# Full-width operands, one expert less of lead and fewer fillers in a five-stage transformer block, with its first loads on two queues

## The edit

x and rows4 are loaded from ScalarE's queue, ahead of its first table load; SyncE's queue begins with zT. In mixture 1 the product of the last expert on VectorE is split into two halves, and its down product waits for them one by one. Three fillers in the attention are removed. In mixture 2 the lead is 2 experts instead of 3 (and with it 4 buffers of hidden values instead of 5), and the gates, their transpose and mb2 are 128 wide or high, padded with zeros by two GpSimd memsets.

```diff
@@ -54,7 +54,7 @@
 
 
 
-AHEAD = 3
+AHEAD = 2
 SHARED_FROM = 5
 B2_AT = 9
 STRIPS = (4, 5, 6, 3)
@@ -102,7 +102,7 @@
         norms, ncol = packed("norms", NORMS)
         zT = sb("zT", [P, B, S])
         z = sb("z", [P, B, 2, D])
-        mb2 = sb("mb2", [NE1, D])
+        mb2 = sb("mb2", [P, D])
         w0 = sb("w0", [P, NE0, 3 * FF0])
         w1 = sb("w1", [P, NE1, 2 * FF1])
 
@@ -128,8 +128,8 @@
         shl, ge, gsel = sb("shl", [P, NE1]), sb("ge", [P, NE1]), sb("gsel", [P, NE1])
         euler = sb("euler", [P, NE0])
         gsum, gall = sb("gsum", [P, 1]), sb("gall", [P, 1])
-        gate0, gate1 = sb("gate0", [P, NE0 - 1]), sb("gate1", [P, NE1])
-        gateT = sb("gateT", [NE1, P])
+        gate0, gate1 = sb("gate0", [P, NE0 - 1]), sb("gate1", [P, P])
+        gateT = sb("gateT", [P, P])
 
         s0 = [sb(f"s0_{k}", [P, FF0]) for k in range(2)]
         h0 = [sb(f"h0_{k}", [P, FF0]) for k in range(2)]
@@ -183,6 +183,7 @@
         m0_gate, m0_up, m0_silu, m0_h, m0_down, m0_x = (sem("m0_" + n) for n in ("gate", "up", "silu", "h", "down", "x"))
         m1_up, m1_ra, m1_rd, m1_down, m1_x = (sem("m1_" + n) for n in ("up", "ra", "rd", "down", "x"))
         a_scores, a_probs, a_out, ban_ready = (sem("a_" + n) for n in ("scores", "probs", "out", "ban"))
+        b2_zeros, gate_zeros = sem("b2_zeros"), sem("gate_zeros")
         d1_ready, y1k_ready, eps_scaled = sem("d1_ready"), sem("y1k_ready"), sem("eps_scaled")
         affine_ready, one_ready = sem("affine_ready"), sem("one_ready")
         k_scores, k_max, k_probs, k_turned, k_copiedd, k_copieda, k_out = (
@@ -232,9 +233,7 @@
             def load(name, tile, src):
                 sp_.dma_start(tile, src).then_inc(loaded[name], 16)
 
-            load("x", X, d["x"])
             load("zT", zT[:, :, :], d["zT"])
-            load("rows4", rows4[:, :], d["rows4"])
             load("z", z[:, :, :, :], d["z"])
             load("rwk", rwk[:, :], d["rwk"])
             load("dec", dec[:, :], d["dec"])
@@ -259,7 +258,8 @@
             for part, to in (("b2", b2_rows), ("bo", bo_rows)):
                 a = at_rows[part][0]
                 load(part + "_rows", to[:, :], d["rows4"][0:1, a:a + D].to_broadcast([P, D]))
-            load("mb2", mb2[:, :], d["mb2"])
+            sp_.wait_ge(b2_zeros, 1)
+            load("mb2", mb2[0:NE1, :], d["mb2"])
             for k in range(NE1 // 4):
                 sp_.dma_start(w1[:, 4 * k:4 * k + 4, :], d["w1"][k]).then_inc(w1_loaded[k], 16)
             sp_.wait_ge(m1_x, NE1 + 1)
@@ -378,6 +378,8 @@
                 else:
                     pe.wait_ge(x_kept, 2)
                 for f in range(NF0):
+                    if e == NE0 - 1 and f == NF0 // 2:
+                        pe.wait_ge(m0_h, NE0 + 1)
                     last = mm(bank[4 + e % 2][:, 0:D], chunk(h0[e % 2], f), chunk(w0[:, e, :], 2 * NF0 + f),
                               f == 0, f == NF0 - 1)
                 last.then_inc(m0_down, 1)
@@ -466,10 +468,6 @@
             def place_values(b):
 
                 return mm(bank[7][:, P * b:P * b + P], spots[:, b, :], dense[:, 2, :])
-
-            def idle_behind_residual():
-
-                pe.matmul(bank[6], zero_bf, zeros, start=False, stop=False, skip_group_check=True)
 
             def rots(g):
                 pe.wait_ge(h_rot, g + 1)
@@ -530,13 +528,10 @@
             place_values(2)
             pe.wait_ge(h_dot, 2)
             rots(1)
-            idle_behind_residual()
             dots(1)
             place_values(3).then_inc(h_v, 1)
-            idle_behind_residual()
             pe.wait_ge(h_dot, 3)
             rots(2)
-            idle_behind_residual()
             rots(3)
 
             idle(3, 3)
@@ -603,7 +598,7 @@
                 if e == 3:
 
                     pe.wait_ge(m_gates, 2)
-                    pe.transpose(bank[7][0:NE1, P:2 * P], gate1[:, :], ident).then_inc(m_gT, 1)
+                    pe.transpose(bank[7][:, P:2 * P], gate1[:, :], ident).then_inc(m_gT, 1)
                 if e == 8:
                     pe.wait_ge(m_gTs, 1)
                     pe.wait_ge(loaded["mb2"], 16)
@@ -623,6 +618,8 @@
                 act.wait_ge(centred, n)
                 act.activation(X, src, ACT.Copy).then_inc(x_kept, 1)
 
+            act.dma_start(X, d["x"]).then_inc(loaded["x"], 16)
+            act.dma_start(rows4[:, :], d["rows4"]).then_inc(loaded["rows4"], 16)
             act.preload_act_table(ACT.Gelu_apprx_tanh)
             turned(0, 0)
             for c in range(2):
@@ -745,7 +742,7 @@
                     act.activation(ge[:, :], shl[:, :], ACT.Exp).then_inc(m_exp, 1)
                 if e == 9:
                     act.wait_ge(m_gT, 1)
-                    act.activation(gateT[:, :], bank[7][0:NE1, P:2 * P], ACT.Copy).then_inc(m_gTs, 1)
+                    act.activation(gateT[:, :], bank[7][:, P:2 * P], ACT.Copy).then_inc(m_gTs, 1)
 
         @block.gpsimd
         def _(pool):
@@ -768,6 +765,8 @@
             for r in (mxr, numr, denr):
                 pool.memset(r[:, 0:1], 0.0)
             pool.memset(npast[:, :].rearrange("p (b t) -> p b t", t=T)[:, :, 0:1], -NEG).then_inc(r_first, 1)
+            pool.memset(mb2[:, :], 0.0).then_inc(b2_zeros, 1)
+            pool.memset(gate1[:, :], 0.0).then_inc(gate_zeros, 1)
 
             inverse_std(0)
             pool.wait_ge(loaded["rows4"], 16)
@@ -976,7 +975,9 @@
                 dve.wait_ge(m0_up, e + 1)
                 if e >= 2:
                     dve.wait_ge(m0_down, e - 1)
-                dve.tensor_tensor(h0[e % 2][:, :], s0[e % 2][:, :], bank[2 + e % 2], ALU.mult).then_inc(m0_h, 1)
+                parts = (slice(0, FF0),) if e < NE0 - 1 else (slice(0, FF0 // 2), slice(FF0 // 2, FF0))
+                for part in parts:
+                    dve.tensor_tensor(h0[e % 2][:, part], s0[e % 2][:, part], bank[2 + e % 2][:, part], ALU.mult).then_inc(m0_h, 1)
 
             def add_expert(e):
                 dve.wait_ge(m0_down, e + 1)
@@ -1111,7 +1112,8 @@
                 dve.scalar_tensor_tensor(X, bank[4 + e % 3][:, 0:D], gate1[:, e:e + 1], X, ALU.mult, ALU.add).then_inc(m1_x, 1)
 
             choose(1, NE1, TOP1)
-            gates(1, NE1, gate1[:, :])
+            dve.wait_ge(gate_zeros, 1)
+            gates(1, NE1, gate1[:, 0:NE1])
             for e in range(NE1):
                 if SHARED_FROM <= e + AHEAD < NE1:
                     rectify(e + AHEAD)
```

## The computation

```python
# x: (32, 32, 128); ctx: (32, 257, 128); LN is a layernorm without scale and shift
x = x + L0_xattn(LN(x), ctx, ctx)   # gelu(LN(x) @ ctx.T) @ ctx, no softmax
x = x + L0_attn(LN(x), ...)         # RWKV: token shift, recurrence over 32 steps, @ Wo
x = x + L0_ffn(LN(x), ...)          # mixture 1
x = x + L1_xattn(LN(x), ctx, ...)   # decoder block: causal self-attention, attention on ctx, relu FFN
x = x + L1_attn(LN(x), ...)         # 16 heads: dot products and "helical" products, softmax, @ Wo
x = x + L1_ffn(LN(x), ...)          # mixture 2

# mixture 1: 1 shared + 7 routed experts, top 2, hidden 512
out = silu(t @ gate_s.T) * (t @ up_s.T) @ down_s.T
for e in range(7): out += combine[:, e] * (silu(t @ gate[e].T) * (t @ up[e].T) @ down[e].T)

# mixture 2: 16 experts, top 3, hidden 256
hidden = relu(einsum('btd,edh->bteh', x, W1) + b1)
expert_out = einsum('bteh,ehd->bted', hidden, W2) + b2
return einsum('bte,bted->btd', gate_topk, expert_out)
```

## Where the time went without the edit

| what | value |
|---|---|
| median of 3 runs | 101.23 us (101.15 to 102.65) |
| the profiled execution | 100.98 us, span 99.3 us on the slowest core (97.6 to 99.3) |
| busy share of the span | TensorE 90%, VectorE 53%, ScalarE 36%, GpSimd 17% |
| the chain that ended last, by engine | TensorE 64%, VectorE 11%, transfers 9%, ScalarE 5%, GpSimd 4% |
| transfers | 15.63 MB, nearly all in one queue; engines busy from about 2.5 to 52 us |

### Its profile

How to read it: one execution, slowest core, us unless ns; L and a number is a source line. 1 busy time by engine, 2 the same in 40 slices (tenths; PEclk the granted TensorE clock), 3 DMA queues, 4 the chain that set the end, 5 groups by cost and what they waited for, 6 DMA issues and landing times.

```text
span 99.3 us, 2159 instructions; the slowest of 8 cores (97.6 to 99.3 us)
## 1 busy us (share of the span) xinstructions
PE 89.0 (90%) x814; PEld 66.4 (67%) x814; DVE 53.0 (53%) x167; ACT 35.3 (36%) x95; POOL 17.0 (17%) x49
## 2 busy tenths in 40 slices
PE   5996779979999999998977995899998889999990
PEld 2363347459999999993523382598654449999990
DVE  0312348717743224446385667257798338876781
ACT  5017528123122221161114120167875138543320
POOL 6201283825000000002040502212100020000000
PEclk9999999999998889999999999999999999999999
DMA  2899999999999995999981000000000000000000
GB/s 36 119 274 273 358 332 322 319 339 361 357 312 386 370 245 139 272 337 357 363 324 50 3 0 0 0 3 0 7 0 7 0 0 0 10 0 0 0 0 26
DMA packets 3666, 15.63 MB, mean 157 GB/s; under 512 B 556, under 2 KB 1220, under 8 KB 3016
## 3 DMA queue, kind: packets, MB, share of 16 engines
q1 hardware_dynamic: 3656, 15.50, 48.8%
HBM read 15.43 MB, written 0.07 MB: 156 GB/s over the span
## 4 chain that ended last, share of the span: by engine, by line
PE 64%; DVE 11%; DMA 9%; ACT 5%; POOL 4%; issue 3%; SPq 2%; DVEq 0%; POOLq 0%
PE low L272 34%; PE high L272 23%; DMA rwk<-in_rwk 9%; PE high L280 2%; SPq L233 2%; DVE yT L890 2%; PE high L285 1%; POOL rs L755 1%; DVE st L858 1%; ACT mixw L640 1%; PE low L280 1%; DVE xc L884 1%; PE high L472 1%; DVE mv L861 1%; ACT xT L620 1%
## 5 line engine op out<-in xcount | busy, mean ns | idle before, releaser
L272 PE MATMUL low<-yT,w 128*128 128x128 f32 x192 | 26.6, 285 | 0.5 <-DVE yT L890 0.5
L272 PEld LDWEIGHTS low<-yT,w 128*128 128x128 f32 x192 | 24.3, 199 | 1.4 <-DVE yT L890 1.2
L280 PE MATMUL high<-zero 128*128 128x512 bf16 x61 | 18.9, 421 | 1.0 <-POOL zero L757 1.0
L272 PE MATMUL high<-w,h 128*128 128x128 f32 x128 | 18.2, 281 | 0.0
L272 PEld LDWEIGHTS high<-w,h 128*128 128x128 f32 x128 | 16.3, 196 | 0.3
L755 POOL TENSOR_TENSOR rs<-mv,half 128x1 f32<-128x1 f32 x9 | 5.2, 582 | 47.1 <-DVE mv L861 47.1
L280 PEld LDWEIGHTS high<-zero 128*128 128x128 bf16 x61 | 6.3, 110 | 7.1 <-issue 3.4
L665 ACT ACTIVATE s<-low 128x512 f32<-128x512 f32 x8 | 4.8, 597 | 17.0 <-PE low L272 17.0
L979 DVE TENSOR_TENSOR h<-s,low 128x512 f32<-128x512 f32 x8 | 5.5, 688 | 9.7 <-PE low L272 8.4
L740 ACT ACTIVATE h<-low,att 128x128 f32<-128x128 f32 x21 | 7.1, 367 | 7.4 <-PE low L272 7.3
L620 ACT ACTIVATE xT<-high 128x128 f32<-128x128 f32 x8 | 2.2, 276 | 14.0 <-PE high L285 13.9
(11 more groups left out here) (228 smaller groups left out, 118.2 us busy)
## 6 DMA issues: line engine op xcount, KB each, us to landing
w<-in_w SPq DMA_DIRECT2D x8, 768.0 KB, 17.4
w<-in_w SPq DMA_DIRECT2D x4, 1024.0 KB, 19.4
att<-in_att SPq DMA_DIRECT2D x1, 1689.5 KB, 28.1
dec<-in_dec SPq DMA_DIRECT2D x1, 653.5 KB, 9.6
zT<-in_zT SPq DMA_DIRECT2D x1, 514.0 KB, 5.3
z<-in_z SPq DMA_DIRECT2D x1, 512.0 KB, 8.2
last_row<-in_att SPq DMA_DIRECT2D x1, 512.0 KB, 27.2
norms<-in_norms SPq DMA_DIRECT2D x1, 384.0 KB, 24.7
```

Source lines behind the costliest of these rows:

```text
L272: return pe.matmul(out, lhsT, rhs, start=start, stop=stop, skip_group_check=True)
L280: pe.matmul(bank[b], zero_bf, zeros, start=True, stop=True)
```

## Measured

Slower: a run takes 3.4% more time than it did.

The kernel became slower: 104.91 us median (104.27 to 105.64) against 101.2 us for the kernel before beside it, a ratio of 1.034 (95% interval 1.0275 to 1.0406). All ratios here leave out executions in which one die's cores ran longer at a lower granted clock, so they are not quotients of the medians. The profiled execution took 104.27 us.

The account below looks back on a forecast made before the run. The kernel was taken as one dependent chain through five stages, TensorE on 64% of it. Gains of 0.5 + 0.2 + 0.15 + 0.4 + 0.25 = 1.5 us, of 101.23 us, gave 99.8 us, range 98.7 to 101.1 us.

Parts of the forecast that it names:

- What x loses by sharing has over 1 us of slack before z: At the start: x, sharing ScalarE's queue, could land later at no cost, with over 1 us to spare before z.
- First loads: At the start: x and rows4 on ScalarE's queue let SyncE issue rwk two slots earlier; 0.5 of 0.85 us counted.
- First mixture: Last two down products of mixture 1: halving the last product on VectorE should close 0.2 us (2.01 against 1.80 us).
- Attention without three fillers: In the attention: the last score products end earlier, but VectorE had waited only 0.15 us for them; gain 0.15 us.
- Second mixture: In mixture 2: even shapes speed bias and down products by 0.4 us; a lead of two shortens a wait by 0.25 us.
- The way to be slower that was named: In the attention: without fillers TensorE's clock falls until the next mixture, some 3.5 us of work doubles; about 103.2 us.

## Afterwards

### Why the prediction was wrong

The forecast was 99.8 us, faster by 1.5 us (which from 101.23 us would be 99.7); measured were 104.91 us, slower by 3.4%. **The main cause is the queue of x.** Moved to ScalarE's queue, x was issued 0.01 us before the 514 KB of zT on SyncE's, shared the transfer engines with it row for row, and landed just after it: 4.5 to 6.5 us after its issue instead of 1.8 to 2.4. With x put back at the head of SyncE's queue and all else of the change kept, the kernel was 0.8% faster than before; with the two loads moved and nothing else changed, it was 4.5% slower.

- **Step that failed: "What x loses by sharing has over 1 us of slack before z".** The slack was there, and the loss was mis-sized. From the statistics on x to the second layernorm took 7.05 us on average over the cores before (9.96 - 2.91), and 5.85 us on a core after where nothing was waited for and the clock was full: 1.2 us of slack. Of it 0.87 us was not before z: x's transpose waited for the nine fillers at the start (it ran 1.87 us after the statistics on average before, 1.00 us on that core after). But x lost 3.5 us on average (statistics at 6.40 instead of 2.91 us), 4.48 us on the slowest core. The engines took rows of the two queues in turns, and x's 128 rows of 512 bytes each gave way to a row of 4,112 bytes of zT: on all eight cores of each of the three kernels that issued the two together (the changed one, the one with 11 more fillers, and the kernel before with only the two loads moved), 88 to 98% of x's rows began within 0.005 us of the end of a row of zT, and x landed 0.1 to 0.3 us after zT. Where zT came 0.32 us later, x landed 2.1 to 3.2 us after its issue. The Trainium skill's page "DMA: Bandwidth & Descriptors", section "Queues, rings and completion order", says that a transfer engine takes turns between the queues that have work, a whole packet at a time, typically of 9 to 17 descriptors. The trace agrees with the turns; their length here was one row, and that measurement decides.
- **What was left out: TensorE's clock at the start.** Its nine fillers end at about 5 us. Before, x was ready by then. After, TensorE stood idle for 3.31 us on the slowest core, and on seven of the eight cores the next fillers of 512 columns came 0.43 us apart, the 1.2 GHz level, instead of 0.215 us, the 2.4 GHz level (four took 1.81 to 1.91 instead of 1.03 us). On five of the seven the granted clock reads 0.50 there. On the other two, the slowest core among them, it reads 1.00; there the nine fillers at the start had run at the same 0.43 us, and the first product behind the wait was already slow (0.45 instead of 0.30 us), so no rise is seen. The Trainium skill's page "TensorE: Matmul & The Clock Gate", Part 1, has such a gate, which follows how busy the engine was; the trace agrees with its two levels. On the average core x to the second layernorm took 7.36 (13.76 - 6.40) instead of the undisturbed 5.85 us, 1.5 us more. With 11 more fillers, and x just as late, the kernel was 1.6% slower instead of 3.4%.
- **The sum on the average core:** 3.5 us of lateness less 1.2 us of slack, and 1.5 us of clock, put the second layernorm 3.8 us later (13.76 instead of 9.96 us). The rest of the change gave 1.33 us back.
- **First loads, counted as 0.5 us of gain:** rwk was issued 0.83 us earlier and landed 0.40 us earlier on average (9.39 instead of 9.79 us), z 0.3 us, zT 0.16 us, since the engines were indeed busy. But the path now ran through x, and of this gain nothing shortened it. (The wait of 1.19 us for z, read from the slowest core before, was 0.19 us at most on the seven others.) Behind the second layernorm 0.22 us were gained on average up to mixture 1, as nothing waited for rwk any more, with that layernorm 3.8 us later. Nor did an earlier rwk show where x came early: with x on ScalarE's queue and zT 0.32 us later, rwk was issued 0.5 us earlier than before, and the kernel gained 1.0%, no more than can be told from the 0.8% with x back on SyncE's.
- **First mixture, 0.2 us:** right. The last two down products took 2.01 us before, and 1.80 us after on the core with the fullest clock; on average the stage is 0.24 us shorter. With the granted clock at 1.00 throughout, it took 24.78 us in the kernel with the two loads moved alone and 24.60 us in the changed kernel with x back, 0.18 us less.
- **Attention without three fillers, 0.15 us:** 0.25 us on all eight cores (17.48 to 17.23 us). The reduction of the second half of the scores, which had waited 0.15 us for TensorE before, now follows the first half without a wait.
- **Second mixture, 0.4 + 0.25 us:** right. The bias and the next down product took 0.67 instead of 1.05 us. The wait ahead of the first down product fell by 0.23 us, and the stage is 0.60 us shorter on the slowest core.
- **The way to be slower that was named,** the clock falling in the attention for lack of fillers, at a price of 3.5 us, is not in the changed kernel's trace. But it did happen in three other kernels without these fillers (the changed one with x put back on SyncE's queue, with zT issued 0.32 us later, with 11 more fillers at the start): on 6 of their 24 cores the granted clock read 0.50 for a part of 71 to 77 us, and the attention took 17.90 to 17.96 instead of 17.23 us. On the 16 cores of the two kernels that keep the fillers (the kernel before, and that kernel with the two loads moved) it took 17.46 to 17.49 us. So the danger was real, and its price, 0.7 us, was over-sized. The fillers were not put back by themselves; what their removal is worth on the slowest core stays open. What cost the changed kernel its time was the lateness of x and, by the wait that this made, the lower clock at the start.

### What to carry to other kernels

The first load that the chain needs should stand alone at the head of the queues: here a small urgent transfer, issued on another queue at the same instant as a large one, moved row for row with it and landed when the large one did; a third of a microsecond between the issues put it ahead. Before a load is moved, ask what is issued beside it at that moment, and in how many rows, not only how much slack it has. (Fewer rows for x were not tried.) And where fillers keep TensorE's clock up to an expected arrival, a later arrival is paid twice, once for the wait and once for the slower work behind it.

### What had not been expected of the hardware

That a 64 KB transfer, issued 0.01 us ahead of a 514 KB one on another queue, lands after it on every core was not expected; two queues looked like a fair share. They had one, by rows and not by bytes. Nor was x quite first: its issue ended 0.01 to 0.02 us after zT's (0.79 + 0.41 and 0.80 + 0.38 us on core 5), and its first row moved 0.2 to 0.8 us after zT's first in the kernels that issued the two together. The granted clock of the profile does not always tell the level: in the stretch in which the fillers took twice as long (0.43 against 0.215 us) it read 0.50 on cores 0 to 3 and 7, but 1.00 on cores 4 and 5, where the lower level is seen only in the length of the instructions. The halved rate came after idle times of 1.89 to 3.41 us on these seven cores (on cores 4 and 5 the fillers ahead of the wait show no full rate either), and of 2.04 to 3.50 us on all eight cores of the kernel with the two loads moved alone, and not on core 6 after 1.58 us; the timeline of core 6 after:

```profile
5.42 0.29 DVE L857 BATCH_NORM_STATS2 st<-x 128x6 f32<-128x128 f32 x1 [4.50 <-DMA x<-in_x]
...
6.42 0.30 PE L285 MATMUL high<-ident,xc 128*128 128x128 f32 x1 [1.58 <-DVE xc L883]
...
8.29 0.65 PE L272 MATMUL low<-zT,yT 128*32 128x128 f32 x16
...
11.27 0.30 DVE L857 BATCH_NORM_STATS2 st<-low 128x6 f32<-128x128 f32 x1 [1.05 <-PE low L272]
```

On that core x was the earliest and the clock held, and it alone ended ahead of its time before (96.00 against 97.29 us).
